# A Mamba block with a mixture of experts on one core: decayed B and C made by ScalarE straight from PSUM, and the sums of dt*A taken once a sequence

## The chip, the cores and the metric

The kernel runs on one core of one Trainium2 chip. The core has a matrix engine (TensorE, PE in the profile, with its weight loads as PEld), a vector engine (VectorE, DVE), a scalar engine (ScalarE, ACT), GpSimd (POOL) and a queue engine (SyncE, SP). Each works through its own instructions in order, and they wait for each other by semaphores. SBUF is the working memory, PSUM holds the results of matmuls in eight banks of 512 columns. The metric is the device time of one execution in microseconds, the median of several runs.

## The reference, cut to what matters

Eight sequences of 512 tokens of 256 values go through a layer norm, a state space block with a residual, a second norm and a mixture of 64 experts with 6 chosen for a token. The change lies in the state space block. For each sequence:

```
proj = x @ W_in.T                      # z, xBC, dt_raw
xc = silu(conv4(xBC) + conv_b)         # gives x_ssm (4 heads x 128), B (64), C (64)
dt = softplus(dt_raw + dt_bias);  A = -exp(A_log)
A_cs = cumsum(dt * A)                  # within a chunk, for each head
Y_diag = (C B^T * exp(segsum(dt * A))) @ (x_ssm * dt)
states = B^T * exp(A_cs[-1] - A_cs) @ (x_ssm * dt)
state  = state * exp(A_cs[-1]) + states           # from chunk to chunk
Y_off  = C * exp(A_cs) @ state
y = Y_diag + Y_off + D * x_ssm         # then RMS norm, gate by silu(z), W_out
```

The kernel uses chunks ("tiles") of 128 tokens, four a sequence, which gives the same sums.

## The kernel before, in words

Three stages of three neighbouring sequences run beside each other in one iteration `it`: stage A of sequence it+1 (norm, projection, convolution, dt), stage B of sequence it (the state space part, tiles j = 0 to 3), stage C of sequence it-1 (output projection, second norm, router, shared expert). Iterations 1 to 6 stand in a hardware loop of three pairs; iterations -1, 0, 7 and 8 are written out and lack one or two stages. "Sequence n" below means the iteration whose stage B works on n. In odd iterations DVE also has rounds of `take` (the lists of the tokens of each expert, MAX8 and MATCH_REPLACE8 over 512 columns). After iteration 8 come a merge of the lists and the experts with gathers and scatters.

The order on each engine is written out by hand: `fill(...)` sets matmuls of stages A and C between `front`, `turn_c` and `back` of stage B on PE; `iteration` of ACT, POOL and DVE does the same for theirs. Nothing is scheduled by a program.

For tile j of stage B:

- PE `front`: turns x (`bXT`), computes the segment sums (`bSEG`), then into the bank `bSM` the product of C and B (columns 0 to 127), B and C turned so that tokens are partitions (128 to 255), the running sums of dt*A (4 columns) and the totals (2 columns), lines 508 to 513; then `small_ready`.
- ACT: `xd` = x times dt (4 ACTIVATEs with a scale for each token), `Ex` = exp of `bSEG`, and after `cb_ready` `ec` = exp of six columns of `sm`.
- DVE `read_small` (line 1325): `cbm` = C B^T times a triangle times 0.25, `sm` = a copy of 134 columns, then `cb_ready`. DVE `decays` (1337): after `ex_ready` and `ec_ready`, `bd` = B times a decay for each head (tiles 0 to 2, `bd_ready`) and `cs` = C times exp of the running sum times 0.25 (tiles 1 to 3, `cs_ready`).
- POOL: `datri` (input of the segment sums), `Wt` = `Ex` times `cbm`, `xc` = the last product of the convolution's silu (line 1125), squares.
- PE `turn_c` (517): turns `cs` into `bCS`, ACT copies it to `csT`. PE `back` (526): `bd` and `xd` give the new states, then `bY`. DVE `state` (1349) updates S with the totals in `ec`, `tile_out` multiplies by the gate.

Beside these, ACT has the taps of the convolution (`acc`, line 844), two ACTIVATEs a convolution (`cth`, 849 and 851), the router's Exp (`lex`, 924) and the gate's Tanh (`gth`, 931); DVE the convolution (`acc`, 1312 and 1315), the routing (begins with `lex`, 1412, goes on with `gm`, 1444), and the shared expert (`gth`, 1485). "conv(n)" is the n-th of the five convolutions of stage A, "tap" its first step on ACT, m0 to m8 the projections.

## Time and profile before

| | us |
|---|---|
| runs shown (3): median, lowest, highest | 768.55, 768.3, 769.61 |
| profiled execution, its own time | 772.37 |
| its span, first to last instruction | 770.6 |
| busy: PE, DVE, ACT, POOL | 618.2, 523.6, 292.5, 266.0 |
| mean granted clock of TensorE | 0.898 |

The span is what the trace covers; every duration in the trace belongs to the profiled execution, whose time is a little above the median. Busy times of different engines overlap. Matmuls are pipelined and their ends are modelled, and a busy PE can be one that runs at half its clock. An iteration in the loop without `take` rounds takes about 64 us, one with them about 71 us.

In a timeline the bracket behind a row is the idle time of the engine just before it and what ended it. A group by form gives the total busy time and the mean of one in ns.

### The profile page before, as it was taken

Reading aid. Unit: us, or ns where it says so; the run is one execution under the profiler, and the core shown is the slowest. Engines: PE = TensorE matmul, PEld = TensorE weight load, DVE = VectorE, ACT = ScalarE, POOL = GpSimd, SP = SyncE. Lnnn points to the kernel's source line nnn. Section 1 sums busy time; section 2 is a strip of 40 time slices with the busy share of each in tenths; the row PEclk is TensorE's granted clock in tenths of the full one; section 3 lists DMA queues with packets and bytes.
Section 4 is the critical chain, followed back from the end, with each engine's and each line's share of the span. In section 5 each row is a group of like instructions: output and inputs, shape, how many; then the busy total and the mean of one; then the engine's idle time right before and its main releaser. Section 6 shows DMA issues by size and latency. Waiting matters only on the chain.

```text
span 770.6 us, 11322 instructions
## 1 busy us (share of the span) xinstructions
PE 618.2 (80%) x3217; PEld 413.6 (54%) x3217; DVE 523.6 (68%) x1588; ACT 292.5 (38%) x704; POOL 266.0 (35%) x278
## 2 busy tenths in 40 slices
PE   3758798989988989998889899897865189767860
PEld 2326466657655655764566576565653176444530
DVE  1635748886897888689788868977687936434510
ACT  3344444454553345455334545423201025333420
POOL 3132433342523334143233425233212053456632
PEclk9988998899998989999998999998896669989975
DMA  9000200102102010210201020044052139865422
GB/s 297 12 1 1 62 1 1 36 1 90 35 0 91 0 34 0 89 34 0 89 0 34 0 89 7 0 127 116 1 173 69 62 86 269 225 178 109 71 28 28
DMA packets 37360, 49.09 MB, mean 64 GB/s; under 512 B 4064, under 2 KB 32448, under 8 KB 37184
## 3 DMA queue, kind: packets, MB, share of 16 engines
q1 hardware_dynamic: 32320, 40.17, 16.9%
q0 software_dynamic: 4992, 8.39, 6.2%
q8 instruction: 16, 0.26, 0.1%
q14 instruction: 32, 0.26, 0.1%
HBM read 34.63 MB, written 12.88 MB: 62 GB/s over the span
## 4 chain that ended last, share of the span: by engine, by line
DVE 34%; PE 31%; issue 14%; DMA 12%; ACT 5%; POOL 1%; DVEq 1%; POOLq 0%; ACTq 0%; SPq 0%
DMA out_y<-cth,sidxi 11%; PE bR L595 9%; DVE acc L1312 6%; PE bR L610 4%; PE bY L551 2%; DVE acc L1315 2%; DVE dtv L1291 2%; PE bY L552 2%; PE bSEG L505 2%; DVE first L1520 2%; DVE keys L1523 1%; DVE sc L1413 1%; DVE xr L1261 1%; PE bCS L538 1%; PE bY L554 1%
## 5 line engine op out<-in xcount | busy, mean ns | idle before, releaser
L595 PE MATMUL bR<-front 128*128 128x512 f32 x288 | 155.6, 678 | 27.8 <-DVE acc L1315 26.0
L595 PEld LDWEIGHTS bR<-front 128*128 128x128 f32 x288 | 56.5, 211 | 88.7 <-issue 50.5
L1125 POOL TENSOR_TENSOR xc<-cth,acc 128x512 f32<-128x512 f32 x40 | 51.0, 1275 | 143.7 <-ACT cth L851 143.1
L1312 DVE SCALAR_TENSOR_TENSOR acc<-bR,cw,acc 128x511 f32<-128x511 f32 x80 | 59.8, 747 | 22.7 <-ACT acc L844 19.7
L1132 POOL TENSOR_TENSOR sq<-sq 128x256 f32<-128x256 f32 x32 | 23.3, 727 | 122.2 <-ACT sq L918 122.2
L610 PE MATMUL bR<-wout,g 128*128 128x256 f32 x256 | 63.2, 409 | 2.6 <-DVE ms L1380 2.6
L1221 POOL DMA_INDIRECT out_y<-cth,sidxi x24 | 38.3, 1596 | 63.5 <-ACT cth L1038 29.0
L610 PEld LDWEIGHTS bR<-wout,g 128*128 128x128 f32 x256 | 52.3, 207 | 11.6 <-DVE ms L1380 3.4
L551 PE MATMUL bY<-xc,dskip_diag 128*128 128x128 f32 x256 | 54.4, 296 | 0.9 <-ACT csT L894 0.9
L552 PE MATMUL bY<-Wt,xd 128*128 128x128 f32 x256 | 51.4, 284 | 0.0
L1116 POOL TENSOR_TENSOR Wt<-Ex,cbm 128x512 f32<-128x512 f32 x32 | 42.3, 1321 | 19.8 <-issue 17.2
L1209 POOL DMA_INDIRECT g<-rows,idxT x32 | 31.3, 978 | 47.4 <-issue 42.7
L551 PEld LDWEIGHTS bY<-xc,dskip_diag 128*128 128x128 f32 x256 | 41.3, 201 | 9.1 <-issue 9.1
L844 ACT ACTIVATE acc<-bR,cb,cw 128x512 f32<-128x512 f32 x40 | 31.1, 777 | 31.7 <-PE bR L595 31.1
L552 PEld LDWEIGHTS bY<-Wt,xd 128*128 128x128 f32 x256 | 41.0, 201 | 0.0
L918 ACT ACTIVATE sq<-bY 128x512 f32<-128x512 f32 x32 | 19.0, 593 | 52.8 <-PE bY L554 42.4
L554 PE MATMUL bY<-csT,S 128*128 128x128 f32 x192 | 37.9, 280 | 0.0
L859 ACT ACTIVATE front<-bR 128x512 f32<-128x512 f32 x32 | 19.1, 597 | 46.8 <-PE bR L595 46.7
L1371 DVE TENSOR_TENSOR g<-bY,sz 128x512 f32<-128x512 f32 x32 | 22.1, 690 | 21.4 <-ACT sq L918 20.7
L908 ACT ACTIVATE xd<-bXT,dth 128x128 f32<-128x128 f32 x128 | 36.5, 378 | 0.0
L849 ACT ACTIVATE cth<-acc 128x512 f32<-128x512 f32 x40 | 25.0, 625 | 29.5 <-DVE acc L1315 29.1
L1345 DVE SCALAR_TENSOR_TENSOR cs<-sm,ec 128x256 f32<-128x256 f32 x24 | 32.5, 1353 | 2.8 <-ACT ec L884 2.8
(232 smaller groups left out, 1341.5 us busy)
## 6 DMA issues: line engine op xcount, KB each, us to landing
rows<-xr SPq DMA_DIRECT2D x8, 640.0 KB, 3.3
front<-in_x SPq DMA_DIRECT2D x8, 512.0 KB, 3.7
xres<-in_x SPq DMA_DIRECT2D x8, 512.0 KB, 6.0
out_y<-yo SPq DMA_DIRECT2D x8, 512.0 KB, 4.9
wgu<-in_w_gate SPq DMA_DIRECT2D x12, 192.0 KB, 4.2
wgu<-in_w_up SPq DMA_DIRECT2D x12, 192.0 KB, 4.4
wdr<-in_w_down SPq DMA_DIRECT2D x12, 192.0 KB, 5.4
front<-in_w_gate SPq DMA_DIRECT2D x10, 192.0 KB, 4.4
```

Of the source, the lines that this page charges most:

```text
L551: mm(bY[:, h * P:(h + 1) * P], dskip_diag[:, h], xc[:, par, h, tile], start=True, stop=False)
L552: last = mm(bY[:, h * P:(h + 1) * P], xd[:, b, h], Wt[:, b, h], start=False, stop=(j == 0))
L554: last = mm(bY[:, h * P:(h + 1) * P], S[:, b, a], csT[:, b, h], start=False, stop=True)
L595: last = mm(dst[:], win[:, k, m * P:(m + 1) * P], xnT[:, k, :], start=(k == 0), stop=(k == KD - 1))
L610: last = mm(dst[:, half * D:(half + 1) * D], g[:, par, h, j * P:(j + 1) * P], wout[:, h], start=(h == 0), stop=(h == H - 1))
L908: last = fn(xd[:, j % 2, h], bXT[:, h * HD:(h + 1) * HD], ACT.Copy, scale=dth[:, par, j * H + h:j * H + h + 1])
L1116: tt(Wt[:, b], Ex[:, b], cbm[:, b].rearrange("p (o q) -> p o q", o=1).to_broadcast([P, H, P]), ALU.mult).then_inc(w_ready, 1)
L1125: tt(xc[:, par, c], cth[:, n % 2], acc[:, n % 2], ALU.mult).then_inc(xc_ready, 1)
L1209: nc.gpsimd.indirect_dma_start(out=xg[:, n], out_offset=None, in_=rows[:, :], in_offset=bass.IndirectOffsetOnAxis(ap=idxT[:, i:i + 1], axis=0)
L1221: nc.gpsimd.indirect_dma_start(out=out[:, :], out_offset=bass.IndirectOffsetOnAxis(ap=sidxi[:, t:t + 1], axis=0), in_=oc[:, t % 4], in_off ...
L1312: stt(a[:, k:L], src[:, 0:L - k], cw[:, c, 3 - k:4 - k], a[:, k:L], ALU.mult, ALU.add).then_inc(conv_step, 1)
L1345: stt(cs[:, b], sm[:, b, N:2 * N].rearrange("p (o n) -> p o n", o=1).to_broadcast([P, H, N]), 0.25, ec[:, b, 0:H].rearrange("p (h o) -> p ...
```

## The change

`bd` and `cs` move from DVE to ACT: four ACTIVATEs each, one a head, that read B or C in `bSM` and multiply by a scale for each token (a column of `Ex`, a column of `ec`). They stand in ACT's order right behind `Ex` of the same tile. The copy `sm` and DVE's `decays` are gone. `read_small` keeps `cbm`, now a TENSOR_TENSOR; the factor 0.25 goes into the last step of the first convolution (`cth` of conv(0) is halved, which halves B and C). The sums of dt*A are taken once a sequence, in tile 0, by three matmuls of 16 and 8 columns instead of three for every tile, and `ec` is one Exp of 24 columns in tile 0, with two buffers by the parity of the sequence. PE's `front(j)` waits for `bd_ready` of the tile before it (`cs_ready` of the sequence before it in tile 0) where it waited for `cb_ready`.

```diff
@@ PE front @@
-                        pe.wait_ge(cb_ready, at(s - 1, TILES, TILES - 1))
+                        pe.wait_ge(cs_ready, at(s - 1, TILES - 1, TILES - 2))
...
-                    pe.wait_ge(cb_ready, at(s, TILES, j - 1))
+                    pe.wait_ge(bd_ready, at(s, TILES - 1, j - 1))
...
-                tr(bSM[:, P:2 * P], xc[:, par, 4, tile], ident[:])
-                dcol = dA[:, par, j * H:(j + 1) * H]
-                last = mm(bSM[:, 2 * P:2 * P + H], tri[:], dcol, start=True, stop=True)
-                for hl in range(2):
-                    last = mm(bSM[hl * N:(hl + 1) * N, 2 * P + H:2 * P + H + 2], ones[:, 0:N],
-                              dcol.rearrange("p (a b) -> p a b", b=2)[:, :, hl], start=True, stop=True)
+                last = tr(bSM[:, P:2 * P], xc[:, par, 4, tile], ident[:])
+                if j == 0:
+
+                    cum, tot, end = 2 * P, 2 * P + TILES * H, 2 * P + CUM
+                    mm(bSM[:, cum:tot], tri[:], dA[:, par], start=True, stop=True)
+                    for hl in range(2):
+                        last = mm(bSM[hl * N:(hl + 1) * N, tot:end], ones[:, 0:N],
+                                  dA[:, par].rearrange("p (n b) -> p n b", b=2)[:, :, hl], start=True, stop=True)
                 last.then_inc(small_ready, 1)
@@ ACT @@
+            def cumulative_exp(s, par):
+
+                act.wait_ge(cb_ready, at(s, TILES, 0))
+                if some(s) or s >= 2:
+                    act.wait_ge(s_ready, at(s - 2, 3, 2))
+                fn(ec[:, par], bSM[:, 2 * P:2 * P + CUM], ACT.Exp).then_inc(ec_ready, 1)
+
+            def decays(s, par, j):
+                b = j % 2
                 act.wait_ge(cb_ready, at(s, TILES, j))
...
+                if j == 0:
+                    act.wait_ge(ec_ready, at(s, 1))
+                act.wait_ge(ex_ready, at(s, TILES, j))
+                last = None
+                if j > 0:
...
+                    for h in range(H):
+                        last = fn(cs[:, b, h], bSM[:, P + N:2 * P], ACT.Copy,
+                                  scale=ec[:, par, j * H + h:j * H + h + 1])
+                    last.then_inc(cs_ready, 1)
+                if j < TILES - 1:
...
+                    for h in range(H):
+                        last = fn(bd[:, b, h], bSM[:, P:P + N], ACT.Copy, scale=Ex[:, b, h, P - 1:P])
+                    last.then_inc(bd_ready, 1)
@@ DVE @@
-                stt(cbm[:, b], bSM[:, 0:P], 0.25, tri[:], ALU.mult, ALU.mult)
-                cp(sm[:, b], bSM[:, P:2 * P + 6]).then_inc(cb_ready, 1)
-
-            def decays(s, j):
-                b = j % 2
-                dve.wait_ge(ex_ready, at(s, TILES, j))
-                dve.wait_ge(ec_ready, at(s, TILES, j))
-                if j < TILES - 1:
-                    tt(bd[:, b], sm[:, b, 0:N].rearrange("p (o n) -> p o n", o=1).to_broadcast([P, H, N]),
-                       Ex[:, b, :, P - 1:P].to_broadcast([P, H, N]), ALU.mult).then_inc(bd_ready, 1)
-                if j > 0:
-                    stt(cs[:, b], sm[:, b, N:2 * N].rearrange("p (o n) -> p o n", o=1).to_broadcast([P, H, N]),
-                        0.25, ec[:, b, 0:H].rearrange("p (h o) -> p h o", o=1).to_broadcast([P, H, N]),
-                        ALU.mult, ALU.mult).then_inc(cs_ready, 1)
...
+                tt(cbm[:, b], bSM[:, 0:P], tri[:], ALU.mult).then_inc(cb_ready, 1)
```

ACT in the loop, tile 2 of stage B, before (`x2T` is a copy for the router, `xd` and `Ex` belong to the tile, `lex` is the router's Exp):

```order
L834 ACTIVATE x2T<-bTR 128x512
L900 REGISTER_ALU
L908 ACTIVATE xd<-bXT,dth 128x128 x4
L874 ACTIVATE Ex<-bSEG 128x512
L884 ACTIVATE ec<-sm 128x6
L848 REGISTER_ALU
L849 ACTIVATE cth<-acc 128x512
L851 ACTIVATE cth<-cth 128x512
L921 ISA
L924 ACTIVATE lex<-bR 128x256
```

And the same place now:

```order
L836 ACTIVATE x2T<-bTR 128x512
L925 REGISTER_ALU
L933 ACTIVATE xd<-bXT,dth 128x128 x4
L877 ACTIVATE Ex<-bSEG 128x512
L899 ACTIVATE cs<-bSM,ec 128x64 x4
L908 ACTIVATE bd<-bSM,Ex 128x64 x4
L850 REGISTER_ALU
L851 ACTIVATE cth<-acc 128x512
L854 ACTIVATE cth<-cth 128x512
L946 ISA
L949 ACTIVATE lex<-bR 128x256
```

One short Exp has made room for eight ACTIVATEs, ahead of the two of conv(1) and of the router's Exp.

DVE in the loop at the same tile, before (the last rows of conv(1), the tile's small operations, the first of the routing):

```order
L1315 SCALAR_TENSOR_TENSOR acc<-bR,cw,acc 128x509
L1327 REGISTER_ALU
L1334 SCALAR_TENSOR_TENSOR cbm<-bSM,tri 128x128
L1335 COPY sm<-bSM 128x134
L1342 TENSOR_TENSOR bd<-sm,Ex 128x256
L1345 SCALAR_TENSOR_TENSOR cs<-sm,ec 128x256
L1412 TENSOR_SCALAR lex<-lex 128x256
```

And now:

```order
L1345 SCALAR_TENSOR_TENSOR acc<-bR,cw,acc 128x509
L1357 REGISTER_ALU
L1362 TENSOR_TENSOR cbm<-bSM,tri 128x128
L1430 TENSOR_SCALAR lex<-lex 128x256
L83 ISA
```

The routing's first operation now stands right behind `cbm`, with nothing of DVE's own between them.

## Rows read from the trace of the kernel before

**Rows 1.** The page: busy time, share, instructions; then the chain that ended last.

```profile
PE 618.2 (80%) x3217; PEld 413.6 (54%) x3217; DVE 523.6 (68%) x1588; ACT 292.5 (38%) x704; POOL 266.0 (35%) x278
...
DVE 34%; PE 31%; issue 14%; DMA 12%; ACT 5%; POOL 1%; DVEq 1%; POOLq 0%; ACTq 0%; SPq 0%
```

**Rows 2.** Groups by form: line, operation, count | busy, mean ns | idle before.

```profile
L1345 DVE SCALAR_TENSOR_TENSOR cs<-sm,ec 128x256 f32<-128x256 f32 x24 | 32.5, 1353 | 2.8 <-ACT ec L884 2.8
...
L1342 DVE TENSOR_TENSOR bd<-sm,Ex 128x256 f32<-128x256 f32 x24 | 18.2, 759 | 5.5 <-ACT ec L884 5.5
...
L1335 DVE COPY sm<-bSM 128x134 f32<-128x134 f32 x32 | 9.2, 288 | 0.0
```

**Rows 3.** Groups by form on ACT, nearest to the new ACTIVATEs.

```profile
L908 ACT ACTIVATE xd<-bXT,dth 128x128 f32<-128x128 f32 x128 | 36.5, 378 | 0.0
...
L859 ACT ACTIVATE front<-bR 128x512 f32<-128x512 f32 x32 | 19.1, 597 | 46.8 <-PE bR L595 46.7
...
L1032 ACT ACTIVATE acc<-bY 128x256 f32<-128x256 f32 x32 | 12.3, 384 | 11.5 <-PE bY L767 11.5
```

**Rows 4.** Timeline of ACT: start us, us, engine, line, operation, count, idle before.

```profile
312.29 1.14 ACT L908 ACTIVATE xd<-bXT,dth 128x128 f32<-128x128 f32 x4
```

**Rows 5.** Timeline of DVE, sequence 4, tile 2.

```profile
344.55 0.28 DVE L1334 SCALAR_TENSOR_TENSOR cbm<-bSM,tri 128x128 f32<-128x128 f32 x1
...
348.05 0.28 DVE L1412 TENSOR_SCALAR lex<-lex 128x256 f32<-128x256 f32 x1
```

**Rows 6.** Timeline of ACT, the same tile.

```profile
345.07 0.21 ACT L884 ACTIVATE ec<-sm 128x6 f32<-128x6 f32 x1 [1.48 <-DVE sm L1335]
...
345.18 0.61 ACT L849 ACTIVATE cth<-acc 128x512 f32<-128x512 f32 x1
...
346.36 0.36 ACT L924 ACTIVATE lex<-bR 128x256 f32<-128x256 f32 x1
```

**Rows 7.** Timeline of POOL, sequence 4.

```profile
346.53 1.31 POOL L1125 TENSOR_TENSOR xc<-cth,acc 128x512 f32<-128x512 f32 x1
...
363.52 1.27 POOL L1125 TENSOR_TENSOR xc<-cth,acc 128x512 f32<-128x512 f32 x1 [2.97 <-ACT cth L851]
```

**Rows 8.** Timeline of DVE: the same operation beside POOL, then alone (sequence 7).

```profile
363.58 1.24 DVE L1444 TENSOR_SCALAR gm<-grp 128x32 f32<-128x32 f32 x1
...
557.97 0.18 DVE L1444 TENSOR_SCALAR gm<-grp 128x32 f32<-128x32 f32 x1
```

**Rows 9.** Timeline of DVE, sequence 4, tile 3.

```profile
358.67 0.28 DVE L1334 SCALAR_TENSOR_TENSOR cbm<-bSM,tri 128x128 f32<-128x128 f32 x1
...
360.75 0.67 DVE L1485 SCALAR_TENSOR_TENSOR gth<-gth,bR 96x512 f32<-96x512 f32 x1
```

**Rows 10.** Timeline of DVE, sequence 4, tile 1.

```profile
328.29 0.29 DVE L1334 SCALAR_TENSOR_TENSOR cbm<-bSM,tri 128x128 f32<-128x128 f32 x1 [0.34 <-PE bSM L513]
...
331.00 1.53 DVE L1312 SCALAR_TENSOR_TENSOR acc<-bR,cw,acc 128x511 f32<-128x511 f32 x2 [0.25 <-ACT acc L844]
```

**Rows 11.** Timeline of PE behind waits: sequences 0, 4 and 7.

```profile
95.28 0.69 PE L523 MATMUL bCS<-ident,cs 128*128 128x128 f32 x2 [2.28 <-DVE cs L1345]
...
95.76 4.92 PE L595 MATMUL bR<-front 128*128 128x512 f32 x8
...
360.88 0.44 PE L523 MATMUL bCS<-ident,cs 128*128 128x128 f32 x2 [1.18 <-DVE cs L1345]
...
361.48 3.70 PE L595 MATMUL bR<-front 128*128 128x512 f32 x8 [0.16 <-DVE gth L1485]
...
529.98 0.69 PE L523 MATMUL bCS<-ident,cs 128*128 128x128 f32 x2 [3.82 <-DVE cs L1345]
...
531.28 1.13 PE L576 MATMUL bTR<-ident,xr 128*128 128x128 f32 x4 [0.61 <-DVE xr L1261]
...
542.64 0.69 PE L523 MATMUL bCS<-ident,cs 128*128 128x128 f32 x2 [0.69 <-DVE cs L1345]
```

**Rows 12.** Stretch: us; busy (count) of PE, PEld, DVE, ACT, POOL; granted clock, DMA share, GB/s.

```profile
96.00:98.00 2.00, 2.00 (x3) 0.77 (x3) 0.00 (x0) 1.93 (x4) 0.00 (x0) 0.50 0.00 0
```

More of the change, by code:

```diff
@@ L50 @@
 ROUNDS = CAP // 8
+CUM = TILES * (H + H // 2)
 def overlaps(c):
@@ L153, in build @@
         cbm = sb("cbm", [P, 2, P])
-        sm = sb("sm", [P, 2, P + 6])
-        ec = sb("ec", [P, 2, 6])
+        ec = sb("ec", [P, 2, CUM])
         Wt = sb("Wt", [P, 2, H, P])
@@ L850, in conv_tanh @@
                 act.wait_ge(cth_step, at(s, 5, n))
-                fn(cth[:, n % 2], cth[:, n % 2], ACT.Copy, bias=1.0).then_inc(cth_ready, 1)
+                unit = 0.5 if n == 0 else 1.0
+                fn(cth[:, n % 2], cth[:, n % 2], ACT.Copy, bias=unit, scale=unit).then_inc(cth_ready, 1)
             def z_tanh(s, n):
@@ L874, in seg_exp @@
                 fn(Ex[:, b].rearrange("p h q -> p (h q)"), bSEG[:], ACT.Exp).then_inc(ex_ready, 1)
-                act.wait_ge(cb_ready, at(s, TILES, j))
-                if j >= 2:
-                    act.wait_ge(s_ready, at(s, 3, j - 2))
-                    if j == 3:
-                        act.wait_ge(cs_ready, at(s, 3, 0))
-                elif some(s) or s > 0:
-                    act.wait_ge(s_ready, at(s - 1, 3, 2))
-                    act.wait_ge(cs_ready, at(s - 1, 3, 2 if j == 1 else 1))
-                fn(ec[:, b], sm[:, b, P:P + 6], ACT.Exp).then_inc(ec_ready, 1)
+            def cumulative_exp(s, par):
[5 more added lines that the diff above has]
+                b = j % 2
+                act.wait_ge(cb_ready, at(s, TILES, j))
+                if j == 0:
[3 more added lines that the diff above has]
+                if j > 0:
+                    if j == 3:
+                        act.wait_ge(cst_ready, at(s, 3, 0))
+                    elif some(s) or s > 0:
+                        act.wait_ge(cst_ready, at(s - 1, 3, j))
+                    for h in range(H):
[3 more added lines that the diff above has]
+                if j < TILES - 1:
+                    if j == 2:
+                        act.wait_ge(ds_ready, at(s, 3, 0))
+                    elif some(s) or s > 0:
+                        act.wait_ge(ds_ready, at(s - 1, 3, 2 if j == 0 else 1))
+                    for h in range(H):
+                        last = fn(bd[:, b, h], bSM[:, P:P + N], ACT.Copy, scale=Ex[:, b, h, P - 1:P])
+                    last.then_inc(bd_ready, 1)
             def copy_c(s, j):
@@ L937, in iteration @@
                     seg_exp(it, 0)
+                    cumulative_exp(it, par)
+                    decays(it, par, 0)
                 if hasA:
@@ L951, in iteration @@
                     seg_exp(it, 1)
+                    decays(it, par, 1)
                 if hasA:
@@ L969, in iteration @@
                     seg_exp(it, 2)
+                    decays(it, par, 2)
                 if hasA:
@@ L984, in iteration @@
                     seg_exp(it, 3)
+                    decays(it, par, 3)
                 if hasC:
@@ L1329, in read_small, with state @@
                     dve.wait_ge(w_ready, at(s, TILES, j - 2))
-                    dve.wait_ge(ec_ready, at(s, TILES, j - 2))
                 elif some(s) or s > 0:
                     dve.wait_ge(w_ready, at(s - 1, TILES, j + 2))
-                    dve.wait_ge(ec_ready, at(s - 1, TILES, j + 2))
-                stt(cbm[:, b], bSM[:, 0:P], 0.25, tri[:], ALU.mult, ALU.mult)
-                cp(sm[:, b], bSM[:, P:2 * P + 6]).then_inc(cb_ready, 1)
-            def decays(s, j):
-                b = j % 2
-                dve.wait_ge(ex_ready, at(s, TILES, j))
-                dve.wait_ge(ec_ready, at(s, TILES, j))
-                if j < TILES - 1:
-                    tt(bd[:, b], sm[:, b, 0:N].rearrange("p (o n) -> p o n", o=1).to_broadcast([P, H, N]),
-                       Ex[:, b, :, P - 1:P].to_broadcast([P, H, N]), ALU.mult).then_inc(bd_ready, 1)
-                if j > 0:
-                    stt(cs[:, b], sm[:, b, N:2 * N].rearrange("p (o n) -> p o n", o=1).to_broadcast([P, H, N]),
-                        0.25, ec[:, b, 0:H].rearrange("p (h o) -> p h o", o=1).to_broadcast([P, H, N]),
-                        ALU.mult, ALU.mult).then_inc(cs_ready, 1)
-            def state(s, j):
+                tt(cbm[:, b], bSM[:, 0:P], tri[:], ALU.mult).then_inc(cb_ready, 1)
+            def state(s, par, j):
+                total = TILES * H + j * (H // 2)
+                if j == 1:
+                    dve.wait_ge(ec_ready, at(s, 1))
                 b, nb = j % 2, (j + 1) % 2
@@ L1360, in state @@
                     for a in range(2):
-                        last = stt(S[:, nb, a], S[:, b, a], ec[:, b, H + a:H + a + 1],
+                        last = stt(S[:, nb, a], S[:, b, a], ec[:, par, total + a:total + a + 1],
                                    bCS[:, 2 * P + a * HD:2 * P + (a + 1) * HD], ALU.mult, ALU.add)
@@ L1588, in iteration @@
                     ln1_in(a, ap)
-                if hasB:
-                    decays(it, 0)
                 if isinstance(it, int) and it == -1:
@@ L1607, in iteration @@
                 if hasB:
-                    state(it, 0)
+                    state(it, par, 0)
                     tile_out(it, par, 0)
                     read_small(it, 1)
-                    decays(it, 1)
                 if hasA:
@@ L1620, in iteration @@
                 if hasB:
-                    state(it, 1)
+                    state(it, par, 1)
                     tile_out(it, par, 1)
@@ L1626, in iteration @@
                     read_small(it, 2)
-                    decays(it, 2)
                 if isinstance(it, int) and it == NSEQ:
@@ L1635, in iteration @@
                 if hasB:
-                    state(it, 2)
+                    state(it, par, 2)
                     tile_out(it, par, 2)
                     read_small(it, 3)
-                    decays(it, 3)
                 if hasC:
```

## The prediction

> **What bounds the kernel now.** I read four views of the profile in this order. First the page: PE is busy for 80% of the span, DVE 68%, ACT 38%, and the chain that ended last is DVE for 34% and PE for 31% [rows 1]. So neither engine alone is the bound; they hand the end to each other. Second the groups by form, for what the change removes [rows 2] and for the nearest things to what it adds [rows 3, 4]. Third the timelines of DVE, ACT and POOL around one token tile, because the change moves work between three engines that all work in a fixed order [rows 5 to 10]. Last the timeline of PE, for what it waits for, and its granted clock behind such a wait [rows 11, 12]. A sequence has four tiles, 0 to 3. Six of the eight iterations that hold stage B are in the loop and carry all three stages; the first (sequence 0) has no stage C, the last (sequence 7) no stage A.
>
> **What goes from DVE.** 24 `cs` of 1353 ns, 24 `bd` of 759 ns and 32 `sm` of 288 ns: 32.5 + 18.2 + 9.2 = 59.9 us, and 8.3 us of idle time before them for `ec` [rows 2], together 68 us, some 8.5 us a sequence. If DVE alone set the end, that would be the gain. It is not, since ACT takes the work over and DVE then waits for ACT.
>
> **What comes on ACT.** 192 ACTIVATEs of 128x64 from PSUM, each with a pointer scale. The plain ones cost 384 ns at 256 and 597 ns at 512 columns, 0.83 ns a column; the 128x128 with a pointer scale costs 378 ns [rows 3], so 64 columns cost about 378 - 53 = 325 ns. Four of the 128x128 take 1.14 us [rows 4], so one follows another every (1.14 - 0.378)/3 = 0.25 us; with 64 columns fewer I take 0.20 us (estimate), the bounds are 0.11 us (what follows the 128x6 `ec`, 345.07 to 345.18 [rows 6]) and 0.25 us. Eight (`cs` and `bd`) cost 1.6 us in tiles 1 and 2, four 0.8 us in tiles 0 and 3: 38 us in all, on an engine that works in order.
>
> For the same price the Trainium skill ("ScalarE: Activation LUTs", What ACT_TABLE_LOAD costs) gives 186 ns plus 0.833 ns a column, 93 ns for a pointer operand and an overlap of 93 ns. By it one every 0.24 us (estimate), and the sum below would come out 3.8 us higher; its 0.29 us for 128 columns stands against the trace's 0.25 us.
>
> **A tile, step by step.** Let T be the start of `cbm` on DVE. `cb_ready` comes at T+0.29 (without `sm`), ACT's first `cs` starts at T+0.32, the last of four ends near T+1.25, where before `cs` was done at T+3.5 in tile 2 (344.55 to 348.05 [rows 5]). PE's turn of C can thus come 2.2 us earlier. What stands behind the eight ACTIVATEs in ACT's queue comes later:
>
> Tile 1: the first tap stands behind them, and DVE's conv(0) waits for it. Before, conv(0) started at T+2.71 (328.29 to 331.00, idle for the tap [rows 10]). Now T + 0.32 + 1.6 + 0.82 (tap and handover) = T+2.74. DVE is rid of 2 us of work and starts conv(0) at the same moment: 0. `cbm` itself waited 0.34 us for the small matmuls [rows 10], of which three pairs are gone from tiles 1 to 3; but ACT's own `Ex` holds the start back, so -0.1 us stays. In the iterations with `take` rounds DVE is busy without a gap up to there, and what is gone ahead of it counts: `sm` of tile 0 0.2 us, `bd` of tile 0 0.34 us: -0.5 us.
>
> Tile 2: behind the eight stand the tanh of conv(1) and the router's Exp, for which DVE's routing waits. From the first of the tanh to the router's Exp are 1.18 us (345.18 to 346.36 [rows 6]), the Exp takes 0.37 us: the routing can start at T + 0.32 + 1.6 + 1.18 + 0.4 = T+3.5, exactly as before (348.05 - 344.55 [rows 5]). And here something new collides. POOL's `xc` starts as soon as the tanh is done, at 346.53, 1.35 us after the tanh's start [rows 6, 7]; before, DVE was still in `cs`. Now `xc` starts at T+3.27 and ends at T+4.54, and DVE's first routing operation, a TENSOR_SCALAR with one SBUF input, wants to start at T+3.5. That such an operation is held by POOL the trace shows with `gm`: 0.18 us with POOL idle, 1.24 us when `xc` (363.52, 1.27 us) had started just before it, with the end 0.03 us behind that of `xc` [rows 7, 8]. So it ends at T+4.57 instead of 348.05 + 0.28 = T+3.78: +0.8 us.
>
> The Trainium skill ("SBUF — State Buffer", Who interferes with whom) states this as a lock on a port pair that DVE's copies and TENSOR_SCALARs in a 2-port mode share with GpSimd and that holds for a whole instruction; by that rule, the trace agrees with `gm`, and it speaks against this change in tile 2.
>
> Tile 3: four ACTIVATEs, then the gate's Tanh (about 0.6 us), for which `gth` waits: T+1.74 instead of T+2.08 (358.67 to 360.75 [rows 9]), -0.34 us. PE turns C at T+1.3 instead of T+2.2 (360.88, after 1.18 us of waiting [rows 11]); copy, tanh and `xc` follow 0.9 us earlier, so `gm` ends 0.9 us earlier. After that PE, which starts its m7 only when `gth` is read, holds the next step at -0.8 us.
>
> Sum in the loop: without takes -0.1 + 0.8 - 0.8 = -0.1 us; with takes -0.5 + 0.8 - 0.8 = -0.5 us; three of each, -1.8 us.
>
> **First and last sequence.** Here PE has less to fill in and waits for `cs` itself. Sequence 0, tile 3: 2.28 us idle [rows 11] go almost whole (`cs` is 1 us earlier behind `cbm`, and `cbm` 1.4 us earlier, since tile 2's turn, copy and three small matmuls come earlier): -2.3 us. Sequence 7: tile 1 waits 3.82 us for `cs`, then 0.61 us for `xr` [rows 11]; the turn can come 2 us earlier, but `xr` is a TENSOR_SCALAR that then stands beside POOL's `datri` and `Wt`: between -0.8 us and -2.9 us, I take -1.9 us. Tile 2: 0.69 us for `cs` and then the copy, and half a microsecond of small matmuls: -1.3 us. Tile 3: the small matmuls, -0.5 us. Together -3.7 us. Behind that stands DVE's merge and the experts' part, which the change does not touch and which only move forward.
>
> **Sum.** -1.8 - 2.3 - 3.7 = -7.8 us. The profiled execution took 772.37 us (span 770.6 us and 1.8 us around it); the median of the runs is 768.55 us, 3.8 us lower, so the forecast is 764.6 us for a profiled run and 760.8 us, said as 761 us, for the median.
>
> **Rivals.** (A) The likeliest: ACT's queue gives most of the 68 us back; 761 us, own range 756 to 766.
> (B) Slower. In tile 3 of the loop PE comes to the turn of C earlier than before, but `cbm` comes 0.7 us later (tile 2's hold), so PE's idle time grows from 1.18 us to about 1.5 us. After 2.28 us of idle time the eight matmuls behind it took 4.92 us, after 1.18 us the same eight took 3.70 us [rows 11]. The granted clock from 96 to 98 us was 0.50 [rows 12], the lower level of 1.2 GHz, and PE had stood still for 2.28 us and run two matmuls before. If it falls in all six, +7.2 us; and if ACT's ACTIVATEs come only every 0.25 us, 6 x 2 x 0.4 = +4.8 us. 768.55 - 7.8 + 12 = 773 us. From an interval of 0.25 us it decides alone with the clock. For it: the growth of the gap. Against it: 1.18 us did no harm in sequence 4.
> (C) Nothing measurable: 0.25 us an ACTIVATE, `xr` held whole, the clock as before: -7.8 + 4.8 + 1.0 = -2.0 us, and half of sequence 0's gain lost as well gives 768 us.
> (D) More gain: the routing isn't held (DVE gets in first, +0.8 x 6 goes: -4.8 us), and the matmuls behind sequence 0's and 7's shorter waits run at the full clock, -1.2 us and some -2 us: 753 us. Against it: POOL's `xc` is released 0.2 us ahead of DVE each time.
> (E) DVE is the bound after all and the 68 us are real: 700 us. The rows against it are conv(0)'s wait for the tap and that ACT stands ahead of `lex` and `gth`; it gets next to nothing.
>
> **Chances.** A 0.52, D 0.18, C 0.12 (0.08 of it within 0.2%), B 0.17, E 0.01. 0.2% is 1.5 us, about what a measurement of this kernel can tell from no change: faster (below 767.0 us) 0.52 + 0.18 + 0.01 + 0.04 = 0.75, same 0.08, slower 0.17. The range, 752 to 770 us, leaves out most of B and the end of D.
>
> **What would show it.** `sm` is gone, DVE's busy time falls by about 60 us to 465, ACT's rises by 192 x 0.325 less 5 to about 350 us as counted. Step by step: four `cs` span 0.9 us; conv(0) in the loop still starts 2.7 us after `cbm` and now waits for the tap; the first routing operation, `lex`, is 0.28 us before and about 1 us now, ending with POOL's `xc`; `gth` waits for ACT; PE's idle time ahead of the turn of C in sequence 7, tile 1, is some 2 us instead of 3.8. The forecast is wrong if the ACTIVATEs come every 0.3 us or more, if `lex` stays at 0.28 us, or if the matmuls behind tile 3's turn take 4.9 us in the loop.

## The result, and the profile after

The changed kernel takes 763.84 us (median of 20 runs, 759.58 to 769.11), the kernel before 769.04 us beside it (20 runs, 763.43 to 771.46): ratio 0.9933, 95% interval 0.9915 to 0.9952, so 5.2 us less. Timed again with the experiments it gave 0.9934 (0.9902 to 0.9966). The profiled execution of it has a span of 758.2 us, a second one 757.7 us; the kernel before, profiled twice, 770.6 and 770.5 us. The traces repeat each other closely, and they stand 12 us apart where the medians stand 5 us apart: the two profiled executions of before took 772.4 and 772.2 us, at or beyond the slow end of its runs, and those of after 760.0 and 759.5 us, each the second fastest of the runs that it stands among. The mean granted clock was 0.898 and 0.896 in the one pair, 0.911 and 0.908 in the other. Why they fell so, no run here settles. So sizes below that come from traces say where time goes, and only the ratios say how much.

The page of the changed kernel, to be read against [rows 1]:

```profile
PE 593.5 (78%) x3073; PEld 393.3 (52%) x3073; DVE 473.4 (62%) x1508; ACT 327.3 (43%) x872; POOL 263.7 (35%) x278
PEclk9788998999999899999998999999996779899985
```

and the two groups by form that it adds (busy us, mean ns of one, idle time before):

```profile
L899 ACT ACTIVATE cs<-bSM,ec 128x64 f32<-128x64 f32 x96 | 22.2, 314 | 25.8 <-DVE cbm L1362 25.4
L908 ACT ACTIVATE bd<-bSM,Ex 128x64 f32<-128x64 f32 x96 | 22.5, 334 | 0.7
```

DVE lost 50 us of busy time, ACT gained 35 us, PE lost 25 us, and the execution lost 5. The two groups are the new work on ACT: 192 ACTIVATEs, 22 us a group by busy time. Both engines moved less than the prediction's signs had it: on DVE `lex` grew by 5.4 us in all, on ACT neighbouring ACTIVATEs overlap, and the forecast had counted each at its full length. PE's clock (in tenths, 40 slices) is not at its full level all along in either kernel; its dips come up again below.

A table by way, each the sum of differences between starts of `cbm` in DVE's timeline, six loop iterations (sequences 1 to 6), in us:

| kernel | tile 0 to 1 | 1 to 2 | 2 to 3 | 3 to next 0 | loop | sequence 0, `cbm` to next | sequence 7, tile 0 to 3 |
|---|---|---|---|---|---|---|---|
| before | 92.1 | 101.5 | 84.6 | 123.7 | 401.8 | 58.9 | 39.5 |
| after | 90.0 | 105.1 | 90.0 | 118.0 | 403.1 | 54.6 | 34.4 |
| before, second trace | 92.0 | 101.4 | 84.5 | 123.5 | 401.5 | 58.5 | 39.7 |
| after, second trace | 90.0 | 105.2 | 90.0 | 117.9 | 403.1 | 54.6 | 34.4 |

The loop gained nothing: what the ways behind tiles 0 and 3 gave (-2.1 and -5.7), the ways behind tiles 1 and 2 took back (+3.6 and +5.5). The first and last sequence gave 4.3 and 5.1 us. What stands behind the last `cbm`, mostly the experts' part, which the change doesn't touch, was 4.0 us shorter (3.9 in the second pair); over all thirteen traces it takes 213.7 to 219.6 us, though no kernel here changes it, so a third of the 12 us between the traces can't be credited to the change. By these ways a loop iteration of the kernel before takes 63.5 to 66.6 us without `take` rounds and 68.8 us with them.

Sequence 4, tile 2, on DVE, POOL and ACT of the changed kernel (start, us, engine, line, operation; the bracket is the idle time before), against [rows 5 to 7]:

```profile
340.74 0.28 DVE L1362 TENSOR_TENSOR cbm<-bSM,tri 128x128 f32<-128x128 f32 x1
344.28 1.19 DVE L1430 TENSOR_SCALAR lex<-lex 128x256 f32<-128x256 f32 x1 [3.26 <-ACT lex L949]
...
344.05 1.27 POOL L1155 TENSOR_TENSOR xc<-cth,acc 128x512 f32<-128x512 f32 x1 [1.60 <-ACT cth L854]
...
341.05 0.93 ACT L899 ACTIVATE cs<-bSM,ec 128x64 f32<-128x64 f32 x4 [1.28 <-DVE cbm L1362]
341.85 0.94 ACT L908 ACTIVATE bd<-bSM,Ex 128x64 f32<-128x64 f32 x4
342.64 0.68 ACT L851 ACTIVATE cth<-acc 128x512 f32<-128x512 f32 x1
343.34 0.63 ACT L854 ACTIVATE cth<-cth 128x512 f32<-128x512 f32 x1
343.88 0.36 ACT L949 ACTIVATE lex<-bR 128x256 f32<-128x256 f32 x1
```

This is what the change does in tile 2. DVE has nothing between `cbm` and `lex` and stands for 3.26 us, because ACT works through eight ACTIVATEs and two of the tanh before the router's Exp. `lex` starts 3.54 us after `cbm`, as late as before (3.50), and now beside POOL's `xc`, so that it takes 1.19 us instead of 0.28 us and ends 0.15 us behind `xc`.

### The profile page after: what moved, and what is told of

Its sections match the earlier page's. It is cut to its first block and busy times, and to the rows that moved or that the text cites. A ratio compares the mean times of both kernels' runs of the same rounds, so it can differ in the third digit from the quotient of the medians.

```text
span 758.2 us, 11111 instructions
## 1 busy us (share of the span) xinstructions
PE 593.5 (78%) x3073; PEld 393.3 (52%) x3073; DVE 473.4 (62%) x1508; ACT 327.3 (43%) x872; POOL 263.7 (35%) x278
## 5 line engine op out<-in xcount | busy, mean ns | idle before, releaser
L597 PE MATMUL bR<-front 128*128 128x512 f32 x288 | 153.0, 668 | 42.6 <-DVE acc L1345 32.7
L597 PEld LDWEIGHTS bR<-front 128*128 128x128 f32 x288 | 56.0, 209 | 101.7 <-issue 48.4
L612 PE MATMUL bR<-wout,g 128*128 128x256 f32 x256 | 60.5, 397 | 2.0 <-DVE ms L1398 2.0
L612 PEld LDWEIGHTS bR<-wout,g 128*128 128x128 f32 x256 | 50.4, 200 | 10.3 <-DVE ms L1398 2.8
L899 ACT ACTIVATE cs<-bSM,ec 128x64 f32<-128x64 f32 x96 | 22.2, 314 | 25.8 <-DVE cbm L1362 25.4
```

The lines of the kernel that those rows point to most:

```text
L597: last = mm(dst[:], win[:, k, m * P:(m + 1) * P], xnT[:, k, :], start=(k == 0), stop=(k == KD - 1))
L612: last = mm(dst[:, half * D:(half + 1) * D], g[:, par, h, j * P:(j + 1) * P], wout[:, h], start=(h == 0), stop=(h == H - 1))
```

## The experiments

Each ran beside the kernel before. Ratios are to that kernel; the medians of before were 770.28 us beside the first four experiments, 767.35 us beside the next three and 770.36 us beside the last four.

**The changed kernel once more.** 

> The changed kernel itself once more, for a second trace and as the partner of the three beside it. Both theories: ratio to the kernel before 0.991 to 0.995. Theory 1 (the loop's lost 3 us are the clock): in tile 1 of all six loop iterations the four conv matmuls behind PE's idle time of 1.9 us take about 3.5 us for four again, and the way from cbm of tile 1 to cbm of tile 2 is 16.5 us in every iteration with a chooser's turn. Rival (one execution's accident): in some iterations they take 2.0 us, as in two iterations of the kernel before.

Measured: 764.65 us, ratio 0.9934 (0.9902 to 0.9966). All three iterations without takes again had the four conv matmuls of tile 1 slow (2.6, 3.5 and 2.4 us against 2.0 at the full clock) and 16.5 to 16.6 us to the next `cbm`. The rival (an accident of one execution) falls, though in two of the three the matmuls lost 0.5 us and not the 1.5 us expected.

**ACT's queue: bd later.** In tile 1 `bd` stands behind `tap(0)`. In tile 2 two things move: the router's Exp goes ahead of the two tanh, and `bd` behind them.

```diff
                 if hasA:
                     tap(a, 0)
+                if hasB:
+                    decay_b(it, par, 1)
...
                     decays(it, par, 2)
-                if hasA:
-                    conv_tanh(a, 1)
                 if hasC:
                     router_exp(c)
+                if hasA:
+                    conv_tanh(a, 1)
+                if hasB:
+                    decay_b(it, par, 2)
```

> The changed kernel, with the four ACTIVATEs for bd put later in ACT's queue: in tile 1 behind the first tap, in tile 2 behind the router's Exp and the two of conv(1)'s tanh (the Exp ahead of the tanh). Theory 1 (what stands behind the eight ACTIVATEs in ACT's queue sets the loop): conv(0) starts 2.35 us after cbm instead of 3.15, lex about 1.5 us after cbm instead of 3.54 and takes 0.28 us since POOL's xc comes later; per loop iteration 0.8 us in tile 1 (1.8 us if PE's shorter idle time keeps its clock up) and 1.5 to 2 us in tile 2, so 14 us less than the changed kernel (range 9 to 22). Rival (PE's chain of matmuls holds the loop, DVE only waits at another place): conv(0) and lex come earlier all the same, but the next cbm doesn't, 0 to 4 us less.

(`decays` makes `cs` alone here, `decay_b` makes `bd`.) Measured: 747.31 us, ratio 0.9680 (0.9646 to 0.9714), 17 us less than the changed kernel. Tile 2 on DVE and ACT:

```profile
333.17 0.28 DVE L1370 TENSOR_TENSOR cbm<-bSM,tri 128x128 f32<-128x128 f32 x1
334.72 0.29 DVE L1438 TENSOR_SCALAR lex<-lex 128x256 f32<-128x256 f32 x1 [1.27 <-ACT lex L951]
...
333.48 0.93 ACT L898 ACTIVATE cs<-bSM,ec 128x64 f32<-128x64 f32 x4 [1.27 <-DVE cbm L1370]
334.28 0.40 ACT L951 ACTIVATE lex<-bR 128x256 f32<-128x256 f32 x1
334.55 0.66 ACT L851 ACTIVATE cth<-acc 128x512 f32<-128x512 f32 x1
335.23 0.63 ACT L854 ACTIVATE cth<-cth 128x512 f32<-128x512 f32 x1
335.77 0.91 ACT L910 ACTIVATE bd<-bSM,Ex 128x64 f32<-128x64 f32 x4
```

Nothing was taken away, the same ACTIVATEs stand in another order. `lex` comes 1.55 us after `cbm` instead of 3.54, is not held, and the way to tile 3 is 12.35 us in every iteration instead of 15.0. In all six the way 2 to 3 fell by 16.0 us, the way 1 to 2 by 4.2 us; conv(0) came only 0.6 us earlier (2.53 us after `cbm`, 2.35 expected), since the tap waits there for PE's matmuls. The theory stands: with the same work on every engine, the order on ACT alone was worth 19 us of the loop. The run doesn't tell the two moves of tile 2 apart. Its trace is only 8.6 us shorter than the changed kernel's: the first and last sequence were 3.4 us longer each and the part behind the last `cbm` 3.5 us, and the profiled execution was the slowest of its six.

**POOL held back.**

```diff
+                    if hasC:
+                        pool.wait_ge(c_step, at(it - 1, C_CHAIN, 0))
                     conv_silu(a, ap, 1)
```

> The changed kernel, with POOL's xc of conv(1) held until DVE has done the routing's first operation (lex). Theory 1 (xc's hold on lex costs 0.8 us in each loop iteration, as forecast): lex takes 0.28 us instead of 1.19 us and the way from cbm of tile 2 to cbm of tile 3 falls from 15.0 to 14.2 us, so 5 us less than the changed kernel. Rival (the hold only moves to the operations behind, or PE holds tile 3 anyway): within 1 us of the changed kernel; then lex is short but the reciprocal behind it or a later operation is longer, or DVE waits 0.8 us at another place.

Measured: 757.71 us, ratio 0.9853 (0.9817 to 0.9889), 7 us less than the changed kernel; the trace gives 5.4 us for the way from tile 2 to 3 (84.6 against 90.0). The same place:

```profile
341.38 0.29 DVE L1432 TENSOR_SCALAR lex<-lex 128x256 f32<-128x256 f32 x1 [3.26 <-ACT lex L949]
341.70 1.75 DVE L1433 RECIPROCAL sc<-lex 128x256 f32<-128x256 f32 x1
...
341.83 1.27 POOL L1155 TENSOR_TENSOR xc<-cth,acc 128x512 f32<-128x512 f32 x1 [2.29 <-DVE lex L1432]
```

DVE waits as long as before (3.26 us), `lex` is 0.29 us, and the reciprocal behind it runs for the 1.75 us that it takes in every trace although `xc` now starts 0.13 us behind it; `xc` takes its usual 1.27 us. So of these two only the TENSOR_SCALAR was held, the hold costs 0.9 us an iteration, and it is passed on whole. The rival (it only moves) falls.

**The small matmuls back in every tile.** Tiles 1 to 3 make the three small products again, into columns that nothing reads.

```diff
+                else:
+                    mm(bSM[:, spare_c:spare_c + H], tri[:], dcol, start=True, stop=True)
+                    for hl in range(2):
+                        last = mm(bSM[hl * N:(hl + 1) * N, spare_c + H:spare_c + H + 2], ...)
```

> The changed kernel, with the three small matmul products per tile also made in tiles 1 to 3 (into columns that nothing reads), as the kernel before made them. Theory 1 (what the small matmuls did was to shorten PE's idle time ahead of tile 1's conv matmuls, and so keep its clock): that idle time falls from 1.9 to about 1.4 us, two or more of the six iterations have four conv matmuls in 2.0 instead of 3.5 us, 1.5 us less each, and the first and last sequence lose 1.5 us: 1 us less than the changed kernel, range 5 less to 1 more. Rival (they cost what they take on PE): 0.35 to 0.45 us in 24 tiles, up to 9 us more than the changed kernel.

Measured: 766.15 us, ratio 0.9936 (0.9913 to 0.9959): the changed kernel's, within what can be told. PE's idle time ahead of tile 1's conv matmuls fell from 1.89 to 1.36 us as expected, one of three iterations ran them at the full clock, and the loop took the same 402.9 us. In the trace the first and last sequence lost 1.9 and 4.4 us, more than the 1.5 us expected; 3.3 of the 4.4 us lie in tile 2 of the last, where the granted clock was 0.50 again (the clock there comes up below), and the timed runs don't show it. So the small matmuls are worth nothing in the loop; at the ends trace and times disagree, and their price there stays open between 0 and 6 us.

**The tap and the router's Exp ahead of everything.** As the run with `bd` put later, but in tile 1 `tap(0)` and in tile 2 `router_exp` also stand ahead of `cs`. The router's Exp moves only in the loop; the tap moves in sequence 0 too, which the expectation leaves out.

```diff
+                if hasA:
+                    tap(a, 0)
+                if hasB:
                     decays(it, par, 1)
-                if hasA:
-                    tap(a, 0)
+                    decay_b(it, par, 1)
...
+                if hasA and hasC:
+                    router_exp(c)
+                if hasB:
                     decays(it, par, 2)
```

> The changed kernel, and in loop iterations the first tap stands ahead of all eight ACTIVATEs of tile 1 and the router's Exp ahead of all eight of tile 2 (bd behind conv(1)'s tanh, as in the run with bd alone put later); in the first and last sequence the order is the changed kernel's. Theory 1 (queue order on ACT sets the loop): conv(0) starts 1.5 to 1.7 us after cbm instead of 3.15 (2.53 with bd alone put later), lex at 1.0 us instead of 3.54 (1.55); tile 2 to tile 3 takes 11.8 us instead of 15.0 (12.35), PE's idle time ahead of tile 1's conv matmuls falls to about 0.4 us and they take 2.0 us in every iteration, so the way from tile 1 to tile 2 is 14.1 us in the iterations without takes. In sum 8 us less than with bd alone put later (735 to 742 us). Rival (PE's turn now waits for cs, which comes later): the same intervals as with bd alone put later, or longer, and the time is 745 us or more.

Measured: 739.42 us, ratio 0.9630 (0.9596 to 0.9663). The total is as expected, the way there is not. conv(0) did not come at 1.5 us:

```profile
316.61 0.29 DVE L1376 TENSOR_TENSOR cbm<-bSM,tri 128x128 f32<-128x128 f32 x1
319.14 1.53 DVE L1356 SCALAR_TENSOR_TENSOR acc<-bR,cw,acc 128x511 f32<-128x511 f32 x2 [2.24 <-ACT acc L846]
...
318.33 0.78 ACT L846 ACTIVATE acc<-bR,cb,cw 128x512 f32<-128x512 f32 x1 [1.09 <-PE bR L597]
319.01 0.92 ACT L897 ACTIVATE cs<-bSM,ec 128x64 f32<-128x64 f32 x4
```

With its queue free, ACT's tap waits 1.09 us for PE's projection (L597). 2.53 us after `cbm` is thus PE's limit in the iterations without takes (the five other kernels whose tap isn't behind `bd` and that take the sums once a sequence show 2.52 to 2.54 us), and I had read ACT's queue as the only one. Nor did the conv matmuls of tile 1 keep their clock in every iteration: without takes they took 2.9, 2.0 and 3.3 us. In the iterations with takes ACT has made the tap before `cbm` in two of three, and conv(0) started right behind `cbm` there; that is where the way 1 to 2 came down (94.9 us in all, from 101.0 with `bd` alone put later).

**The decays on DVE, straight from PSUM.** ACT makes only `ec`, once a sequence; no copy `sm`.

```diff
+                    tt(cs[:, b], bSM[:, P + N:2 * P].rearrange("p (o n) -> p o n", o=1).to_broadcast([P, H, N]),
+                       ec[:, par, j * H:(j + 1) * H].rearrange("p (h o) -> p h o", o=1).to_broadcast([P, H, N]),
+                       ALU.mult).then_inc(cs_ready, 1)
...
+                    tt(bd[:, b], bSM[:, P:P + N].rearrange("p (o n) -> p o n", o=1).to_broadcast([P, H, N]),
+                       Ex[:, b, :, P - 1:P].to_broadcast([P, H, N]), ALU.mult).then_inc(bd_ready, 1)
```

> The changed kernel, with bd and cs made by DVE straight from PSUM, one TENSOR_TENSOR each (no sm copy), ACT only makes ec once a sequence. Theory 1 (the gain of taking the copy and the hold by POOL off DVE would have been there without ACT's queue): with one operand in PSUM they take 0.42 us each and are not held by POOL; conv(0) starts about 1.7 us after cbm, lex about 2.2 us after it, held until POOL's xc ends at 3.3; per loop iteration 3 us less than the changed kernel, 735 to 750 us. Rival (DVE is the bound, the work has to go from it): they cost 1.3 us as in the kernel before, and the time is 765 us or more.

**The sums alone.** As the run above, but DVE copies B and C to `sm` and reads them there: of the change only the sums once a sequence are left (with the factor 0.25 in the convolution, and `cs` ahead of `bd`).

```diff
-                tt(cs[:, b], bSM[:, P + N:2 * P]...
+                cp(sm[:, b], bSM[:, P:2 * P]).then_inc(cb_ready, 1)
+                tt(cs[:, b], sm[:, b, N:2 * N]...
```

> The second part of the change alone: the sums of dt*A by three matmuls a sequence and one Exp a sequence, while DVE copies B and C to sm and makes bd and cs from it, as the kernel before did. Theory 1 (this part is worth little in the loop, and the first and last sequence gain from the small matmuls that are gone): bd and cs from SBUF are still held by POOL (1.3 us), conv(0) starts 2.2 to 2.7 us after cbm, lex 3.2 to 3.5 us after it; 1 to 4 us less than the kernel before. Rival (the sums are what the change gained with): as fast as the changed kernel or faster, 5 us or more less than the kernel before.

Measured: from PSUM 741.77 us, ratio 0.9659 (0.9616 to 0.9701); the sums alone 750.12 us, ratio 0.9768 (0.9734 to 0.9802). The first lies in its range, 21 us below the changed kernel by the ratios, with conv(0) again at PE's 2.53 us and not at 1.7. The two kernels differ in where the operand lies, and with it in the copy (32 of 0.28 us) that DVE makes for it; the 8 us between them are the worth of both together. One `bd` on DVE (ns, shortest/median/longest, then first and last start), first from PSUM:

```profile
L1353 DVE TENSOR_TENSOR bd<-bSM,Ex x24: 411/414/425, 54.5 to 513.7; 128x256 f32<-128x256 f32 x24
```

then from SBUF:

```profile
L1356 DVE TENSOR_TENSOR bd<-sm,Ex x24: 417/1512/1533, 54.5 to 527.7; 128x256 f32<-128x256 f32 x24
```

and the timeline of the latter, DVE and then POOL in tile 2 of sequence 4:

```profile
334.01 0.28 DVE L1334 TENSOR_TENSOR cbm<-bSM,tri 128x128 f32<-128x128 f32 x1
334.21 0.28 DVE L1335 COPY sm<-bSM 128x128 f32<-128x128 f32 x1
334.58 0.43 DVE L1348 TENSOR_TENSOR cs<-sm,ec 128x256 f32<-128x256 f32 x1
334.93 1.53 DVE L1356 TENSOR_TENSOR bd<-sm,Ex 128x256 f32<-128x256 f32 x1
336.38 1.36 DVE L1425 TENSOR_SCALAR lex<-lex 128x256 f32<-128x256 f32 x1
...
334.62 1.54 POOL L1118 TENSOR_TENSOR Wt<-Ex,cbm 128x512 f32<-128x512 f32 x1 [1.51 <-issue]
336.11 1.47 POOL L1127 TENSOR_TENSOR xc<-cth,acc 128x512 f32<-128x512 f32 x1
```

`bd` starts 0.3 us behind POOL's `Wt` and ends 0.3 us behind it; `lex` ends the same way behind `xc`. With one operand in PSUM no `bd` of 24 is longer than 425 ns, `Wt` or not. The `cs` of the kernel before shows the same:

```profile
L1345 DVE SCALAR_TENSOR_TENSOR cs<-sm,ec x24: 411/1330/1485, 68.6 to 553.2; 128x256 f32<-128x256 f32 x24
```

In its timeline 23 of the 24 ran beside an operation of POOL that had started ahead of them, and each of these ended 0.27 to 0.29 us behind it; the one that ran alone took 411 ns. So of the 1353 ns of `cs` in [rows 2], 0.4 us was work and the rest waiting for POOL.

The sums alone miss their range (1 to 4 us less were expected) on the good side: 17 us less than before, and 13 us less than the whole change. The rival had said "as fast as the changed kernel or faster", and it holds: of the 2.3% of the time that the sums win alone, the move to ACT gave back 1.7.

**Which part of the sums.** Three runs: the kernel before again; the kernel before with `cs` ahead of `bd`; the sums alone with `bd` ahead of `cs`.

> The kernel before once more, for a second trace of it. Theory 1 (the clock behind PE's idle time ahead of tile 1's conv matmuls differs between executions): the same waits, the tile-to-tile ways equal within 0.1 us wherever no matmul runs at the low level, and the ways from tile 1 to tile 2 differ by 1 to 2 us in some sequences; span 762 to 772 us. Rival (the profiled execution was a typical one): every way within 0.1 us of the first trace, span 770 us.

> The kernel before, with cs ahead of bd on DVE and nothing else changed. Theory 1 (what the sums alone gained, 17 us, comes from the Exp that no longer stands between sm and the decays, and from the small matmuls): 0 to 4 us less than the kernel before. Rival (it comes from the order, since PE's turn of C waits for cs and nothing soon waits for bd): 8 us or more less.

> The run with the sums alone, with bd ahead of cs as in the kernel before. Theory 1 (the Exp's wait and the small matmuls): at most 4 us slower than the run with the sums alone, 750 to 755 us, and tile 3 to the next tile 0 takes 18.8 us as there. Rival (order): 758 us or more.

```diff
                 # before, cs first
-                if j < TILES - 1:
-                    tt(bd[:, b], ...).then_inc(bd_ready, 1)
                 if j > 0:
                     stt(cs[:, b], ...).then_inc(cs_ready, 1)
+                if j < TILES - 1:
+                    tt(bd[:, b], ...).then_inc(bd_ready, 1)
```

Measured: the kernel before again 770.25 us, ratio 1.0002 (0.9970 to 1.0034), every way within 0.4 us of the first trace and the slow conv matmuls in the same sequences: the theory that the clock differs from one profiled execution of a kernel to the next falls. With `cs` first 769.07 us, ratio 0.9974 (0.9946 to 1.0001): no difference that can be told, as the theory of the Exp has it. The sums with `bd` first 757.41 us, ratio 0.9844 (0.9800 to 0.9888): 7 us slower than the sums alone by the medians, beyond the 750 to 755 expected and just short of the rival's 758, but its trace is 2 us shorter (751.0 against 753.3) and the ways agree to 0.3 us but for tile 1 to 2, where the clock decides. The order is worth somewhere between nothing and 7 us; 12 us of the 17 (8.6 to 15.4 by the interval) remain without it, for the Exp and the small matmuls. Of the sums' 8.2 us in the loop 7.4 lie between tile 3 and the next tile 0, and there the run with the small matmuls back gives these nothing. So in the loop it is the Exp that stood between `sm` and the decays; no run takes the Exp away alone, and the 8.4 us at the two ends stay undivided between Exp, matmuls and clock. The trace has it at tile 3, where DVE can now make `cs` at once:

```profile
348.00 0.28 DVE L1334 TENSOR_TENSOR cbm<-bSM,tri 128x128 f32<-128x128 f32 x1
...
348.56 0.43 DVE L1348 TENSOR_TENSOR cs<-sm,ec 128x256 f32<-128x256 f32 x1
348.91 0.68 DVE L1498 SCALAR_TENSOR_TENSOR gth<-gth,bR 96x512 f32<-96x512 f32 x1
```

`gth` starts 0.91 us after `cbm`, against 2.08 us in [rows 9] and 1.81 us in the changed kernel, and the way from tile 3 to the next tile 0 is 1.2 us shorter than before in five of the six and 1.5 in the other.

**A version meant to beat both.** The decays on DVE from PSUM, and the router's Exp ahead of conv(1)'s tanh.

```diff
-                if hasA:
-                    conv_tanh(a, 1)
                 if hasC:
                     router_exp(c)
+                if hasA:
+                    conv_tanh(a, 1)
```

> The run in which DVE makes bd and cs straight from PSUM, with the router's Exp ahead of conv(1)'s tanh on ACT. Theory 1 (lex is held by POOL's xc, and nothing but the order on ACT sets that): lex starts about 1.1 us after cbm of tile 2 instead of 1.7 and takes 0.28 us instead of 1.37, the way to tile 3 falls from 13.4 to about 11.7 us, 10 us less than that run: 731 us (728 to 736). Rival (PE or ACT becomes the bound of tile 2): 736 us or more, with DVE waiting for a PE matmul or an ACT tanh in front of conv(2), g or cbm.

Measured: 739.72 us, ratio 0.9599 (0.9558 to 0.9640): the rival's number, and not told apart from the kernel with the decays from PSUM (0.9616 to 0.9701). The way 2 to 3 fell nearly as far as expected (to 12.1 to 12.3 us), but `lex` was not free:

```profile
326.92 0.28 DVE L1333 TENSOR_TENSOR cbm<-bSM,tri 128x128 f32<-128x128 f32 x1
327.12 0.41 DVE L1345 TENSOR_TENSOR cs<-bSM,ec 128x256 f32<-128x256 f32 x1
327.45 0.41 DVE L1353 TENSOR_TENSOR bd<-bSM,Ex 128x256 f32<-128x256 f32 x1
327.78 1.01 DVE L1422 TENSOR_SCALAR lex<-lex 128x256 f32<-128x256 f32 x1
...
327.34 1.31 POOL L1117 TENSOR_TENSOR Wt<-Ex,cbm 128x512 f32<-128x512 f32 x1 [1.33 <-issue]
```

`lex`, put ahead of `xc`, ran into `Wt` instead and took 1.01 us; `cs` and `bd`, one operand in PSUM, ran beside `Wt` unharmed. The gain in tile 2 was 7.2 us in the trace, and 3.8 us of it came back between tile 3 and the next tile 0, all in sequences 3 and 5. There `gth` starts 2.40 us after `cbm` instead of 0.53, behind ACT's tanh, which waits for PE:

```profile
279.45 0.59 ACT L931 ACTIVATE gth<-bR 96x512 f32<-96x512 f32 x1 [1.57 <-PE bR L623]
```

So in these two iterations PE is the bound, as the rival had it.

This kernel and the one with tap and Exp first are equal within their intervals, some 30 us below the kernel before and 25 us below the change: one moves the work to ACT with its order put right, the other leaves it on DVE.

## Why the prediction was right, point by point

761 us was forecast and 763.8 us measured, 7.8 us less and 5.2 us. The mechanism (rival A, ACT's queue gives most of the 68 us back) is the one that the runs showed. Several terms were wrong, in the loop even the sign of the sum, and that they add up so close is in part luck.

- **The price of an ACTIVATE, 0.20 us: right.** In sequence 4, tile 1, eight took from 324.92 to 326.50 us, 1.58 us in all, 0.20 us each:

```profile
324.92 0.93 ACT L899 ACTIVATE cs<-bSM,ec 128x64 f32<-128x64 f32 x4
325.72 0.94 ACT L908 ACTIVATE bd<-bSM,Ex 128x64 f32<-128x64 f32 x4
326.50 0.83 ACT L846 ACTIVATE acc<-bR,cb,cw 128x512 f32<-128x512 f32 x1
```

The figures of the Trainium skill ("ScalarE: Activation LUTs", What ACT_TABLE_LOAD costs), by which I had worked out 0.24 us, are too high for this chain.

- **Tile 2, +0.8 us an iteration: right.** 15.0 against 14.1 us, in all six; `lex` was held as `gm` in [rows 8] was, and taking POOL's `xc` out of its way gave the 0.9 us back. The Trainium skill ("SBUF — State Buffer", Who interferes with whom) says that a DVE instruction with two SBUF inputs contends with a GpSimd instruction that reads SBUF, and that one with at most one SBUF input, outside the 2-port modes, does not. The traces agree: `bd` with both inputs in SBUF took up to 1533 ns, with one operand in PSUM at most 425 ns.
- **Tile 3, -0.8 us: right.** 19.07 against 19.98 us to the next tile 0; `gth` 1.81 us after `cbm` (1.74 forecast), `xc` 3.93 us after it instead of 4.85, `gm` 0.58 instead of 1.24 us. PE's idle time ahead of the turn of C fell to 0.44 us; rival B had it grow to 1.5 us.
- **Tile 1, -0.1 us without takes: wrong, this is the step that failed.** It had conv(0) at the same moment as before, and so it was (17.0 us behind `cbm` of tile 0 in both). But it took `cbm` to come 0.1 us earlier where it came 0.35 us earlier, so that conv(0) stood 3.15 us behind it and not 2.74, and it left PE out. Here is PE around `front` in tile 1 of sequence 2, the kernel before and then the changed one:

```profile
194.00 1.98 PE L595 MATMUL bR<-front 128*128 128x512 f32 x4
...
199.21 1.98 PE L595 MATMUL bR<-front 128*128 128x512 f32 x4 [1.26 <-DVE acc L1315]
```

```profile
189.20 1.88 PE L597 MATMUL bR<-front 128*128 128x512 f32 x4
...
194.92 2.52 PE L597 MATMUL bR<-front 128*128 128x512 f32 x4 [1.88 <-DVE acc L1345]
```

PE comes to its wait earlier, since `cbm`'s tile begins 0.35 us earlier and the small matmuls are gone, and conv(0) frees it no earlier; it stands still 1.88 us instead of 1.26, and then runs at the lower level for part of the four. Before, two of three such iterations stayed at the full one (15.1 us to the next `cbm`, 16.3 in the third); now none does (16.5 to 16.6). With POOL held back, one such iteration (sequence 4) kept the full level behind the same idle time, which parts the two causes:

```profile
327.81 1.98 PE L597 MATMUL bR<-front 128*128 128x512 f32 x4 [1.89 <-DVE acc L1347]
```

Its tiles 0 to 2 took 29.5 us, as the fast ones before (29.4), while the three of the changed kernel took 30.4 to 30.5. So the longer idle time cost nothing by itself there, and the lower level costs some 1.0 us where it comes. In the iterations with takes tiles 0 to 2 gave 0.6 us in all where 1.5 had been forecast. Together it makes +3.6 us for the way 1 to 2 and +1.6 us for tiles 0 to 2, where -1.8 us had been forecast. Rival B had this mechanism, but at tile 3, where the matmuls kept their clock (eight in 3.70 us as before). What makes the level fall stays open. Idle time alone doesn't: with `bd` put later it is 1.26 us and one of three iterations was at the full level, with the decays on DVE 1.27 us and all three were, with the sums alone and `bd` first 1.26 us and none was, and in tile 1 of sequence 0 the changed kernel kept the full level behind 1.90 us:

```profile
71.71 1.98 PE L597 MATMUL bR<-front 128*128 128x512 f32 x4 [1.90 <-DVE acc L1345]
```

- **First sequence, -2.3 us: too small.** -4.3 us in the trace. The wait for `cs` fell from 2.28 to 1.34 us, and the eight matmuls behind it took 3.60 instead of 4.92 us [rows 11]: the clock, which rival D had as -1.2 us, came on top. The wait thus gave 0.9 us, not the 2.3 us counted for it, the clock 1.3 us, and the rest of the 4.3 us lies in tiles 0 to 2 (40.9 to 39.1 us).

```profile
92.30 0.44 PE L525 MATMUL bCS<-ident,cs 128*128 128x128 f32 x2 [1.34 <-ACT cs L899]
92.58 3.60 PE L597 MATMUL bR<-front 128*128 128x512 f32 x8
```

- **Last sequence, -3.7 us: too small, for the same reason.** Tile 1 gave 1.5 us (1.9 forecast): the wait for `cs` fell from 3.82 to 2.55 us and that for `xr` grew from 0.61 to 1.56 us, as the bounds had it. Tile 2 gave 3.6 us where 1.3 was forecast. One stretch of 32 matmul records, first before, then after (stretch, busy us of PE, PEld, DVE, ACT, POOL, granted clock, DMA share, GB/s):

```profile
544.20:549.80 5.60, 5.52 (x32) 5.22 (x33) 3.41 (x15) 0.00 (x0) 0.00 (x0) 0.57 0.00 0
```

```profile
538.40:541.80 3.40, 3.36 (x32) 3.22 (x33) 3.23 (x10) 0.00 (x0) 0.00 (x0) 1.00 0.02 5
```

The same work took 5.6 us at a granted clock of 0.57 (mostly the lower level, 1.2 GHz) and 3.4 us at 1.00, a gain of 2.2 us that belongs to no instruction of the change.
- **The first paragraph's 68 us.** The forecast took 59.9 us of DVE work as what the copy and the decays cost. The run from PSUM shows the same decays as 20.0 us of DVE work without a copy and without a hold by POOL (24 of 415 ns and 24 of 416 ns). The question "which engine shall do it" hid a better one, "why does it take 1353 ns".
- **The sums: mis-sized.** I gave them the small matmuls' time alone, and took the Exp's wait to be part of the 68 us that ACT's queue would swallow. Alone they were worth 17 us, three times the whole change.

In sum the forecast's error of 2.6 us hides larger ones of both signs. In the traces the loop gave +1.3 us (-1.8 forecast), the first sequence -4.3 (-2.3), the last -5.1 (-3.7), and what stands behind the last `cbm` -4.0 (0). These make 12 us between two traces, against 5 us between the medians.
